# Building the transposed kernel on the chip, with a new order of the expert blocks and two split roots

## What was changed

The input `xT` is gone. `x` is loaded in two halves on two queues; TensorE transposes the exponentials into two PSUM banks, and ScalarE scales them into `kcT`. The row sums come from VectorE's reductions instead of ScalarE's accumulator; half of the scaling of `kr` is done on ScalarE; both splits of `kcT` are done on VectorE. At the end the order of a block on TensorE and the engine that copies the transposed product are changed; batches 6 and 7 get a root and a normalization each; GpSimd does two of its four additions ahead of the scatters.

```diff
-            for half in range(2):
-                sp.dma_start(x_sb[:, bs, :], x[bs]...).then_inc(x_in[half], 16)
+            sp.dma_start(x_sb[:, 0:HB, :], x[0:HB].rearrange("b n m -> n b m")).then_inc(x_in[0], 16)
...
         # GpSimd
-            pool.wait_ge(kcT_scaled, B)
-            g.tensor_tensor(kcT[:, 1], kcT[:, 0], upper(kcT[:, 0]), ALU.subtract).then_inc(kcT_split, 1)
...
+            rest(4)
+            rest(5)
             pool.wait_ge(slots_filled, 16 * (E + 1))
             for grp in range(3):
                 scatter_rows(grp)
-            for b in range(HB, B):
-                rest(b)
+            rest(6)
+            rest(LAST)
...
         # ScalarE
-            act.dma_start(xT_sb[:], xT.rearrange("b m n -> m b n")).then_inc(xt_in, 16)
+            act.dma_start(x_sb[:, HB:B, :], x[HB:B].rearrange("b n m -> n b m")).then_inc(x_in[1], 16)
             for b in range(B):
                 act.wait_ge(x_in[b // HB], 16)
-                nc.scalar.activation(kr[:, 0, b, :], x_sb[:, b, :], ACT.Exp, scale=-1.0 / MU,
-                                     accum_out=rowsum[:, b:b + 1]).then_inc(exp_done, 1)
+                nc.scalar.activation(kr[:, 0, b, :], x_sb[:, b, :], ACT.Exp, scale=-1.0 / MU).then_inc(exp_done, 1)
+            act.wait_ge(kT_mm, B)
+            act.wait_ge(cs_ready, 2)
+            for b in range(HB, B):
+                nc.scalar.activation(kr[:, 0, b, :], kr[:, 0, b, :], ACT.Copy, scale=rs[:, b:b + 1]).then_inc(kr_scaled, 1)
             for b in range(B):
-                nc.scalar.activation(kcT[:, 0, b, :], xT_sb[:, b, :], ACT.Exp, scale=-1.0 / MU)...
-            for b in range(B):
-                nc.scalar.activation(kcT[:, 0, b, :], kcT[:, 0, b, :], ACT.Copy, scale=cs[:, b:b + 1])...
+                nc.scalar.activation(kcT[:, 0, b, :], bank[6 + b // HB][:, P * (b % HB):P * (b % HB) + P], ACT.Copy,
+                                     scale=cs[:, b:b + 1]).then_inc(kcT_scaled, 1)
...
             h_copy(6)
             feature_copy(7)
             features(1, bank[4])
+            root(6)
             h_copy(7)
-            root(2)
+            root(7)
...
-            for s in range(BLOCKS + 2):
+            for s in range(BLOCKS + 1):
                 ...                                             # silu of block s
-                j = s - 2
+                j = s - 1
                 ...                                             # block_out of block j
-                j = s - 1
-                    nc.scalar.activation(hmidT[:, j % 2], bank[6][:, 0:FC * P], ACT.Copy).then_inc(hmidT_ready, 1)
         # TensorE
-            pe.wait_ge(exp_done, B)
-            mm(bank[0][:, 0:B], ones[:], rowsum[:], start=True, stop=True).then_inc(total_mm, 1)
+            for b in range(B):
+                pe.wait_ge(exp_done, b + 1)
+                nc.tensor.transpose(bank[6 + b // HB][...], kr[:, 0, b, :], ident[:]).then_inc(kT_mm, 1)
+            pe.wait_ge(rows_summed, 2)
+            mm(bank[1][:, 0:B], ones[:], rowsum[:], start=True, stop=True).then_inc(total_mm, 1)
...
-            for s in range(BLOCKS + 3):   # rows s; gate and up s-1; transposes s-2; down s-3
+            for s in range(BLOCKS + 2):   # rows s; gate s-1; transposes s-2; up s-1; down s-2
...
         # VectorE
-            for b in range(B):
-                last = v.tensor_scalar(kr[:, 0, b, :], kr[:, 0, b, :], rs[:, b:b + 1], None, ALU.mult)
+            for half in range(2):
+                dve.wait_ge(exp_done, HB * half + HB)
+                v.tensor_reduce(rowsum[:, bs], kr[:, 0, bs, :], AX.X, ALU.add).then_inc(rows_summed, 1)
...
+            dve.wait_ge(kT_mm, B)
+            for b in range(HB):
+                v.tensor_scalar(kr[:, 0, b, :], kr[:, 0, b, :], rs[:, b:b + 1], None, ALU.mult).then_inc(kr_scaled, 1)
+            dve.wait_ge(kr_scaled, B)
             done(v.tensor_tensor(kr[:, 1], kr[:, 0], upper(kr[:, 0]), ALU.subtract))
             v.tensor_tensor(kr[:, 2], kr[:, 1], upper(kr[:, 1]), ALU.subtract).then_inc(kernels_made, 1)
+            v.memset(kept[:, 0, :], 0.0).then_inc(iz_ready, PARTS)
+            dve.wait_ge(kcT_scaled, B)
+            done(v.tensor_tensor(kcT[:, 1], kcT[:, 0], upper(kcT[:, 0]), ALU.subtract))
+            v.tensor_tensor(kcT[:, 2], kcT[:, 1], upper(kcT[:, 1]), ALU.subtract).then_inc(kernels_made, 1)
...
             residual(7)
+            inverse_root(6)
+            normalize(2, 6)
             moments(7)
-            variances(2)
+            variances(7, 8)
             top(1)
-            inverse_root(2)
-            normalize(2)
+            inverse_root(7)
+            normalize(2, 7)
             choice(1)
...
+            def hidden_features(j):
+                dve.wait_ge(hmidT_mm, j + 1)
+                if j >= 2:
+                    dve.wait_ge(down_mm, j - 1)
+                v.tensor_copy(hmidT[:, j % 2], bank[6][:, 0:FC * P]).then_inc(hmidT_ready, 1)
...
+            base(0)
             to_features(0)
-            for j in range(BLOCKS):
+            base(1)
+            for j in range(BLOCKS + 1):
                 if j + 1 < BLOCKS:
                     to_features(j + 1)
-                hidden(j)
+                if j >= 1:
+                    hidden_features(j - 1)
+                if j < BLOCKS:
+                    hidden(j)
```

More of the change, by code:

```diff
@@ L43, with adaln_attn_ffn @@
 DN_EPS = 1e-8
-def adaln_attn_ffn(nc, x, xT, r, c, wqT, wkT, wvT, woT, bias_cols, bo, modT, router, gate_up, down,
+def adaln_attn_ffn(nc, x, r, c, wqT, wkT, wvT, woT, bias_cols, bo, modT, router, gate_up, down,
                    zero_row, slot_rows, out):
@@ L56, in adaln_attn_ffn @@
         x_sb = sb("x_sb", [P, B, P])
-        xT_sb = sb("xT_sb", [P, B, P])
         r_sb = sb("r_sb", [P, B])
@@ L170, in adaln_attn_ffn @@
         bank = [ctx.enter_context(nc.psum_tensor(f"bank{i}", [P, 512], F32)) for i in range(8)]
-        xt_in = sem("xt_in")
         x_in = [sem(f"x_in_{half}") for half in range(2)]
@@ L184, in adaln_attn_ffn @@
         kcT_scaled = sem("kcT_scaled")
-        kcT_split = sem("kcT_split")
+        kT_mm = sem("kT_mm")
+        rows_summed = sem("rows_summed")
+        kr_scaled = sem("kr_scaled")
         kernels_made = sem("kernels_made")
@@ L247, in adaln_attn_ffn @@
         best_ready = sem("best_ready")
+        hit_ready = sem("hit_ready")
         dn_mm = sem("dn_mm")
@@ L316, in _ @@
         def _(sp):
-            for half in range(2):
-                bs = slice(HB * half, HB * half + HB)
-                sp.dma_start(x_sb[:, bs, :], x[bs].rearrange("b n m -> n b m")).then_inc(x_in[half], 16)
+            sp.dma_start(x_sb[:, 0:HB, :], x[0:HB].rearrange("b n m -> n b m")).then_inc(x_in[0], 16)
             for t, s in ((r_sb, r), (c_sb, c), (cols, bias_cols), (modT_sb, modT)):
@@ L529, in _ @@
         def _(act):
-            act.dma_start(xT_sb[:], xT.rearrange("b m n -> m b n")).then_inc(xt_in, 16)
+            act.dma_start(x_sb[:, HB:B, :], x[HB:B].rearrange("b n m -> n b m")).then_inc(x_in[1], 16)
             for b in range(B):
                 act.wait_ge(x_in[b // HB], 16)
-                nc.scalar.activation(kr[:, 0, b, :], x_sb[:, b, :], ACT.Exp, scale=-1.0 / MU,
-                                     accum_out=rowsum[:, b:b + 1]).then_inc(exp_done, 1)
-            for b in range(B):
-                act.wait_ge(xt_in, 16)
-                nc.scalar.activation(kcT[:, 0, b, :], xT_sb[:, b, :], ACT.Exp, scale=-1.0 / MU).then_inc(exp_done, 1)
-            act.wait_ge(cs_ready, 1)
-            for b in range(B):
-                act.wait_ge(exp_done, B + b + 1)
-                nc.scalar.activation(kcT[:, 0, b, :], kcT[:, 0, b, :], ACT.Copy, scale=cs[:, b:b + 1]
-                                     ).then_inc(kcT_scaled, 1)
+                nc.scalar.activation(kr[:, 0, b, :], x_sb[:, b, :], ACT.Exp, scale=-1.0 / MU).then_inc(exp_done, 1)
[3 more added lines that the diff above has]
+                nc.scalar.activation(kr[:, 0, b, :], kr[:, 0, b, :], ACT.Copy, scale=rs[:, b:b + 1]).then_inc(kr_scaled, 1)
+            for b in range(B):
+                nc.scalar.activation(kcT[:, 0, b, :], bank[6 + b // HB][:, P * (b % HB):P * (b % HB) + P], ACT.Copy,
+                                     scale=cs[:, b:b + 1]).then_inc(kcT_scaled, 1)
             act.wait_ge(norm_in, 1)
@@ L614, in shared_silu, with root @@
                 nc.scalar.activation(sh_silu[:, k % 2], sh_gate[k][:], ACT.Silu).then_inc(sh_silu_done, 1)
[L616 to L620, removed]
+            def root(b):
+                act.wait_ge(var_ready, b - 4)
+                nc.scalar.activation(rstd[:, b:b + 1], var_eps[:, b:b + 1], ACT.Sqrt).then_inc(root_done, 1)
             for t in range(B * G):
@@ L676, in _ @@
             pe.wait_ge(const_made, 3)
-            pe.wait_ge(exp_done, B)
-            mm(bank[0][:, 0:B], ones[:], rowsum[:], start=True, stop=True).then_inc(total_mm, 1)
+            for b in range(B):
+                pe.wait_ge(exp_done, b + 1)
```

(102 more changed lines are left out.)

## The program it belongs to

```python
# Sinkhorn scaling: K from x, r = fside_BxS_0, c = cond_1024; 8 batches of 128 x 128
K = exp(-x / 0.1); K = K / max(K.sum((-2, -1)), 1e-12)
u, v = r, 0
for _ in range(31):              # each step kept only while u still moves
    v = c / max(K.T @ u, 1e-12)
    u = r / max(K @ v, 1e-12)
plan = u * K * v.T
x = x + attention(plan)          # 16 heads, head size 8
h = modulated_product(x, c)      # weight scaled by c and normalized, one product per batch
n = layernorm(h)
e = argmax(n @ router); s = sigmoid(max(n @ router))
xe = n * s                       # each row goes to one of 8 experts
routed = (silu(xe @ gate[e]) * (xe @ up[e])) @ down[e]
shared = (silu(n @ sh_gate) * (n @ sh_up)) @ sh_down
return x + h + routed + shared
```

## The kernel as it stood

| what | value |
|---|---|
| median of 3 runs | 230.66 us |
| the profiled execution's own time | 229.9 us |
| its span in the profile | 227.7 us |
| TensorE busy (matmuls) | 163.6 us, 72% |
| VectorE busy | 154.9 us, 68% |
| ScalarE busy | 103.2 us, 45% |
| GpSimd busy | 135.3 us, 59% |
| mean granted TensorE clock | 0.986 of full speed |

### Profiler output for the unedited kernel

One profiled execution on the slowest core, in us unless ns is written; L12 is line 12 of the kernel. 1 busy time (PEld: TensorE's weight loads), 2 busy tenths in 40 slices (PEclk: granted clock), 3 DMA queues, 4 the chain that ended last, 5 costly groups with the idle time before them and its releaser, 6 DMA issues.

```text
span 227.7 us, 7266 instructions
## 1 busy us (share of the span) xinstructions
PE 163.6 (72%) x2339; PEld 129.5 (57%) x2339; DVE 154.9 (68%) x542; ACT 103.2 (45%) x288; POOL 135.3 (59%) x291
## 2 busy tenths in 40 slices
PE   0214666666666666667989999999999996999920
PEld 0114555555555555556646667666767675888820
DVE  0396666666666666666588999999988585654400
ACT  3752000000000000012989999999995620566520
POOL 7254333333333333338848879999995680388884
PEclk9999999999999999999999999999999999999995
DMA  6992214399993000000000000000000115644442
GB/s 176 238 419 84 36 35 35 87 196 186 181 162 45 0 0 0 0 0 1 3 0 3 0 3 0 3 0 4 1 0 3 47 47 139 124 43 40 38 38 29
DMA packets 20639, 13.93 MB, mean 61 GB/s; under 512 B 1552, under 2 KB 20240, under 8 KB 20368
## 3 DMA queue, kind: packets, MB, share of 16 engines
q1 hardware_dynamic: 17168, 11.71, 24.8%
q0 software_dynamic: 2416, 1.52, 5.6%
q10 hardware_dynamic: 1040, 0.52, 0.8%
HBM read 6.98 MB, written 7.75 MB: 65 GB/s over the span
## 4 chain that ended last, share of the span: by engine, by line
PE 38%; issue 28%; POOL 18%; DVE 5%; POOLq 4%; DMA 2%; ACT 1%; SPq 1%; DVEq 0%; ACTq 0%
PE bank L728 12%; PE bank L739 6%; POOL out_dram L524 5%; POOL u_now L414 3%; POOL u_diff L418 3%; POOL u_diff L416 3%; PE bank L754 3%; POOL u_prev L423 3%; PE bank L942 2%; DMA modT_sb<-modT_dram 2%; PE bank L946 2%; PE bank L965 2%; PE bank L704 2%; POOLq L412 2%; PE bank L833 1%
## 5 line engine op out<-in xcount | busy, mean ns | idle before, releaser
L689 PE MATMUL bank<-inv,kr 128*128 128x1 bf16 (+1 forms) x744 | 24.9, 167 | 22.6 <-DVE inv L1022 16.7
L484 POOL TENSOR_TENSOR probsT<-probsT 128x512 f16<-128x512 f32 x32 | 37.1, 1162 | 6.6 <-ACT probsT L309 6.4
L557 ACT ACTIVATE moved_each<-bank 128x8 f32<-128x8 f32 x31 | 5.5, 178 | 76.2 <-PE bank L698 76.2
L689 PEld LDWEIGHTS bank<-inv,kr 128*128 128x128 bf16 x744 | 22.2, 104 | 25.2 <-DVE inv L1022 19.2
L309 ACT ACTIVATE probsT<-bank 128x512 f16<-128x512 f32 x64 | 34.8, 610 | 0.0
L728 PE MATMUL bank<-kT_head,qT_group 128*128 128x512 f32 x64 | 33.6, 610 | 0.7 <-DVE shifted L1068 0.7
L414 POOL TENSOR_TENSOR u_now<-r_sb,inv 128x8 f32<-128x8 f32 x31 | 7.2, 231 | 41.5 <-DVE inv L1022 39.7
L524 POOL DMA_INDIRECT out_dram<-block_out,block_rows x15 | 23.3, 1556 | 13.4 <-ACT block_out L664 9.8
L739 PEld LDWEIGHTS bank<-ident,probs 128*128 128x128 f32 x128 | 15.8, 141 | 16.5 <-issue 10.7
L689 PE MATMUL bank<-inv,kcT 128*128 128x1 bf16 (+1 forms) x744 | 24.2, 165 | 0.0
L1017 DVE TENSOR_TENSOR_SCAN sums<-bank,floor 128x32 f32<-128x32 f32 x62 | 13.8, 223 | 15.2 <-PE bank L689 15.2
(11 more groups left out here) (185 smaller groups left out, 346.1 us busy)
## 6 DMA issues: line engine op xcount, KB each, us to landing
slot_rows_dram<-block_rows SPq DMA_DIRECT2D x8, 520.0 KB, 13.1
gu_sb<-gate_up_dram SPq DMA_DIRECT2D x1, 2304.0 KB, 10.0
down_sb<-down_dram SPq DMA_DIRECT2D x1, 1152.0 KB, 12.2
block_rows<-slot_rows_dram SPq DMA_DIRECT2D x15, 65.0 KB, 2.0
out_dram<-zero_row_dram SPq DMA_DIRECT2D x1, 960.0 KB, 38.0
x_sb<-x_dram SPq DMA_DIRECT2D x2, 256.0 KB, 4.9
xT_sb<-xT_dram ACTq DMA_DIRECT2D x1, 512.0 KB, 5.3
out_dram<-y_sb SPq DMA_DIRECT2D x2, 256.0 KB, 2.4
```

The source lines that it names most:

```text
L484: g.tensor_tensor(probsT16[:, t % RING, 1], probsT[:, t % RING], probsT16[:, t % RING, 0], ALU.subtract).then_inc(split_done, 1)
L689: last = mm(out[:, COLS * b:COLS * b + PARTS - k], upper(matrix[:, k, b, :]), upper(inv[:, side, 0:PARTS - k, b:b + 1]).rearrange("p k b - ...
```

## Timing with the edit

About level: a run takes 0.43% less time than it did.

The kernel after takes 229.21 us (median of 22 runs, 228.21 to 230.09), the kernel before 230.31 us (median of 22 runs). The ratio is 0.9957 with a 95% interval of 0.9943 to 0.997: about 1 us faster, where 3.85 us were forecast. In the profiled execution the span is 227.3 us beside 227.7 us before.

What follows compares the result with a forecast made beforehand. Two stretches were taken to carry the sum: the start up to the first scan, and router to first scattered expert block, with GpSimd's scatters setting the block pace. 230.66 - 2.1 - 1.75 = 226.8 us, range 225.3 to 228.5.

Steps and rivals of the forecast that it cites:

- The start: Up to the first scan of the 31 scaling steps: scan near 15.3 us instead of 17.39, 2.1 us gained.
- its terms, 1.3, 0.4, 1.6 and 0.4: Start: totals earlier 1.3 us, scaling shared with ScalarE 0.4, row-kernel split without GpSimd's rival split 1.6, clears moved ahead 0.4.
- The block loop: Expert blocks: GpSimd's 1.85 us per scatter exceeds TensorE's roughly 1.67 a block, so reordering gains nothing per block.
- its way to slower: Expert blocks: VectorE's copy or its waits lengthen each to say 2.2 us, 5.2 in all, about 232; slower 0.03.
- Down one slot earlier: First expert block, between first gate product and first result leaving: about 0.7 us gained.
- The three terms of the end: Router to first scattered block: GpSimd additions moved 0.6 us, second base sum later 0.4, down earlier 0.7; together 1.75.
- From the router to the first block: Two GpSimd additions leaving VectorE's expert index, about 0.6 us; second base sum behind first rows' features, about 0.4.

## Looking back

### Why the prediction was wrong

**The main cause.** The change brings 2.2 us at the start and loses 0.9 to 1.4 us of it in the 15 expert blocks, because in the new order TensorE waits in every block for the copy of the transposed product. With TensorE's order alone put back, and the copy left on VectorE, the kernel took 227.77 us instead of 229.21 (by the ratios to the kernel before, 0.992 and 0.9957, 0.9 us less), and GpSimd's scatters took 26.06 us from first to last instead of 28.16.

**The start: right, a little small.** The forecast said that the first scan would come 2.1 us earlier, because x lands sooner and the split of the row kernel no longer runs beside GpSimd's, though VectorE takes over two splits. It came 2.5 us earlier (14.89 us for 17.39), and the new start alone, put into the kernel before, took 227.67 us for 229.87, 2.2 less. The sum behind the 2.1 does not add up: its terms, 1.3, 0.4, 1.6 and 0.4, less the one split of 1.23 us that VectorE does more than before, make 2.5; less both splits, as the forecast wrote, they make 1.2. The 2.80 us split fell to 1.23 once no GpSimd subtraction ran beside it. The Trainium skill, "SBUF — State Buffer", section "SBUF: two separate sides", says that a VectorE operation with two SBUF inputs and a GpSimd operation that reads SBUF lock each other out of a shared port for a whole instruction. The trace agrees: the same subtraction took 2.80 us beside GpSimd's of 2.21 us and 1.23 without.

**The block loop: the step that failed.** The forecast said that TensorE needs roughly 1.67 us a block, below GpSimd's 1.85, "so the reordered blocks gain nothing per block", and took this to mean that they lose nothing either. The 1.67 was TensorE's step in the old order, which gives the copy nearly a whole step. In the new order (gate, the transposes of the block before, up, and down of that block before) only one up product of 0.43 us stands between the transposes (0.21 us of TensorE's time) and down, while transposes, copy and hand-overs take 0.98 us; the block became 2.07 us long and passed GpSimd's 1.85. Over 14 intervals from scatter to scatter this cost 2.1 us (28.16 - 26.06). The forecast named a longer block as its way to slower, but blamed VectorE's copy or its waits and priced it at 2.2 us a block and 5.2 us in all. That TensorE would wait for the copy was right and the price too high; the engine was not the cause: with the copy back on ScalarE in the new order the kernel took 230.63 us and the scatters 29.50 from first to last, and with the copy left on VectorE in the old order they were back at 26.06.

**Down one slot earlier: too large.** 0.7 us was forecast between the first gate product and the first result; the trace shows 3.56 us (193.74 - 190.18) for 4.02 before, 0.46 less. (The three terms of the end, 0.6, 0.4 and 0.7, make 1.7 us; the forecast put 1.75.)

**From the router to the first block: 1.0 us forecast, none of it came.** VectorE's expert index did shrink from 1.24 to 0.39 us, and counted from GpSimd's last two attention passes (169.88 us before, 167.76 after) the shared product behind it began 0.7 us earlier (16.88 for 17.59). But the first row loads wait for the last row scatter to land, and that path was not in the sum. From those passes to the last row scatter lie 15.38 us before, 15.39 with the new start alone and 15.47 after the whole change: the separate roots shift nothing there, and the two additions moved ahead of the scatters stretch two small VectorE steps (0.19 to 0.40 and 0.17 to 0.47 us) in front of the first of them. From the last scatter to the first row load it is 4.15 us after, where it was 2.75. So the first gate product comes 22.42 us behind those passes, where it came after 22.16. With the new start alone the load is as late (4.06 us behind the scatter), and that kernel (227.67 us) is as fast as the one that has everything but the block loop (227.82).

**The account.** About 2.2 us at the start, nothing from the router on and 0.5 at the first result, less 2.1 in the series of scatters, leave 0.6 us, where 1.1 was measured (230.31 - 229.21); executions of one kernel lie further apart than this remainder (228.21 to 230.09).

### What to carry to other kernels

The busy time of an engine in one step of a loop is no more than a lower bound of the step; the step comes near it where each hand-over to another engine and back has other work behind it. Before moving a consumer one step closer to its producer, add up producer, copy and both hand-overs (0.98 us here) and compare with the work that the engine has in that time (0.21 us of transposes and 0.43 of the up product); a shorter way for the first block is paid for in each of the others. And where work ahead of a load is made faster, look first at what the load itself waits for, here the landing of a scatter.

### What the runs showed of the hardware

All five kernels with the new start issued the first row load 4.06 to 4.22 us after GpSimd's last row scatter began; the kernel before did so 2.75 us after. The view of the DMA queues shows, in the window 183.0 to 187.5 us of the kernel after, one packet of instructions (0.02 MB) beside the scatters' packets:

```profile
q0 software_dynamic: 64, 0.13, 9.2%
q8 instruction: 1, 0.02, 1.2%
```

The other four kernels with the new start have one such packet in the same place; the window before the change that answers to it (185.0 to 189.0) has none. In the kernel after no packet was under way from 185.2 to 185.9 us, and then a last one of data of the scatters' queue q0, at 186.0. What SyncE waited for there is shown as the scatter:

```profile
SPq L342 <- DMA slot_rows_dram<-rows,slot: 1.4, 1, 1.4
```

The Trainium skill, "DMA: Bandwidth & Descriptors", section "Why a DMA increments its semaphore by 16 and not by 1", says that a transfer counts as landed only when the last of its DMA engines has reported. The late packet agrees with that. That the instruction packet held it up is a guess: five kernels have both and one has neither, and no run moved it.

An indirect scatter that adds to its target cost GpSimd 1.55 us for 128 rows of 512 bytes, one that only stores 0.96 us for 128 rows of 520 bytes, each with 0.30 us to the next.
